# Clustering loop of a two-layer decoder kernel: when the fourth group's distances are multiplied, and which engine adds and spreads the centroid table

### What does this kernel compute?

```python
H, C, HASH_BITS, KM_ITERS = 16, 25, 16, 10        # x is [2, 512, 128]: b = 2, s = 512

def _kmeans_l1(data, n_clusters, iters):          # data: [tokens, 16] of 0.0 and 1.0
    N = data.shape[0]
    init_idx = jnp.linspace(0, N - 1, n_clusters).astype(jnp.int32)
    cent0 = data[init_idx]
    def step(_, cent):
        dist = jnp.sum(jnp.abs(data[:, None, :] - cent[None, :, :]), axis=-1)
        lab = jnp.argmin(dist, axis=1)
        oh = (lab[:, None] == jnp.arange(n_clusters)[None, :]).astype(data.dtype)
        cnt = oh.sum(0)
        new = oh.T @ data / jnp.maximum(cnt, 1)[:, None]
        return jnp.where((cnt > 0)[:, None], new, cent)
    cent = jax.lax.fori_loop(0, iters, step, cent0)
    dist = jnp.sum(jnp.abs(data[:, None, :] - cent[None, :, :]), axis=-1)
    return jnp.argmin(dist, axis=1)

hsh = (jnp.einsum('bhsd,de->bhse', q, R) > 0).astype(x.dtype)
labels = jax.vmap(lambda dd: _kmeans_l1(dd, C, KM_ITERS))(hsh.reshape(b * h, s, HASH_BITS)).reshape(b, h, s)
```

### Which lines change?

Four things are changed in the clustering loop. TensorE makes the late half of the fourth group's distances ahead of the picks, and the early half, as before, behind them and the first group's sums. VectorE adds the two halves of the picked table in one dense operation of 128 x 200 in place, where it did so in four operations of 32 x 200 that wrote into `spread`. ScalarE then spreads the dense table in four copies of 32 x 200, and signals the table; its own order becomes: late copy of the fourth group, late half of the table, spreading. In the centroids, the old centroid is multiplied by the mask of empty clusters in the operation that makes the mask, which now is waited for, and one product is gone. The number of TensorE's products stays as it was.

```diff
--- before.py
+++ after.py
@@ -1088,7 +1088,10 @@
     ins.then_inc(s("means_spread"), 1)
 
 
-def means_distances(pe, m, p, g):
+LATE, EARLY = (1, "means_late"), (0, "means_early")
+
+
+def means_distances(pe, m, p, g, sides=(LATE, EARLY)):
 
     A, s = m.A, m.sem
     spread = A["spread"].rearrange("p (b pair n) -> p b pair n", b=B, pair=PAIRS)
@@ -1098,7 +1101,7 @@
         pe.wait_ge(s("means_table"), p.count(1, 1))
     if p.turn is not None or p.n * GB + g >= RING:
         pe.wait_ge(s("means_added"), p.count(GB, g + 1 - p.behind(g)))
-    for late, signal in ((1, "means_late"), (0, "means_early")):
+    for late, signal in sides:
         out = m.bank[2 + 2 * p.place(g) + late]
         for four in range(QUADS):
             ins = pe.matmul(out[:, four * 4 * CL:(four + 1) * 4 * CL], code[:, 2 * four + late, t], spread[:, p.b, 2 * four + late, :],
@@ -1132,10 +1135,11 @@
         means_sums(pe, m, Pass(p.turn, p.n - 1), GB - 1)
     means_distances(pe, m, p, 1)
     means_distances(pe, m, p, 2)
+    means_distances(pe, m, p, 3, (LATE,))
     if not last:
         means_pick(pe, m, p.next())
         means_sums(pe, m, p, 0)
-    means_distances(pe, m, p, 3)
+    means_distances(pe, m, p, 3, (EARLY,))
     if not last:
         means_sums(pe, m, p, 1)
         means_distances(pe, m, p.next(), 0)
@@ -1181,6 +1185,18 @@
     act.activation(A["later"][:, p.b * TABLE:(p.b + 1) * TABLE], m.bank[1][:, TABLE:2 * TABLE], ACT.Copy).then_inc(s("means_bits"), 1)
 
 
+def means_spread_table(act, m, p):
+
+    A, s = m.A, m.sem
+    table = A["later"].rearrange("p (b late four c) -> p b four late c", b=B, late=2, four=QUADS)[:, p.b]
+    spread = A["spread"].rearrange("p (b four late j c) -> p b four late j c", b=B, four=QUADS, late=2, j=4)
+    act.wait_ge(s("means_table_summed"), p.count(1, 1))
+    for j in range(4):
+        r = slice(32 * j, 32 * (j + 1))
+        ins = act.activation(spread[r, p.b, :, :, j, :], table[r], ACT.Copy)
+    ins.then_inc(s("means_table"), 1)
+
+
 def means_pass_scalar(act, m, p):
 
     first, last = p.turn is None and p.n == 0, p.turn is None and p.n > 0
@@ -1190,23 +1206,19 @@
     means_late(act, m, p, 2)
     if not last:
         means_both(act, m, p.next())
-        means_later(act, m, p.next())
     means_late(act, m, p, 3)
     if not last:
+        means_later(act, m, p.next())
+        means_spread_table(act, m, p.next())
         means_late(act, m, p.next(), 0)
 
 
 def means_table(dve, own, m, p):
 
     A, s = m.A, m.sem
-    early = m.bank[1][:, 0:TABLE].rearrange("p (late four c) -> p four late c", late=2, four=QUADS)
-    later = A["later"].rearrange("p (b late four c) -> p b four late c", b=B, late=2, four=QUADS)[:, p.b]
-    spread = A["spread"].rearrange("p (b four late j c) -> p b four late j c", b=B, four=QUADS, late=2, j=4)
+    half = slice(p.b * TABLE, (p.b + 1) * TABLE)
     dve.wait_ge(s("means_bits"), p.count(1, 1))
-    for j in range(4):
-        r = slice(32 * j, 32 * (j + 1))
-        ins = dve.tensor_tensor(spread[r, p.b, :, :, j, :], early[r], later[r], ALU.add)
-    ins.then_inc(s("means_table"), 1)
+    dve.tensor_tensor(A["later"][:, half], m.bank[1][:, 0:TABLE], A["later"][:, half], ALU.add).then_inc(s("means_table_summed"), 1)
 
 
 def means_add(dve, m, p, g):
@@ -1250,7 +1262,7 @@
     own(dve.tensor_tensor(A["sum_cnt"].rearrange("p (what hg c) -> p hg what c", what=2, hg=HG), pref[:, :, :, 0:CL],
                           pref[:, :, :, 1:], ALU.subtract))
     cent = A["cent"].rearrange("p (b n) -> p b n", b=B)[:, p.b]
-    dve.tensor_scalar(A["empty"], A["cnt"], 0.0, None, ALU.is_equal)
+    own(dve.scalar_tensor_tensor(out=A["empty"], in0=A["cnt"], scalar=0.0, in1=cent, op0=ALU.is_equal, op1=ALU.mult))
     own(dve.tensor_scalar(A["cnt"], A["cnt"], 1.0, None, ALU.max))
     own(dve.reciprocal(A["inv"], A["cnt"]))
 
@@ -1259,10 +1271,9 @@
     own(dve.tensor_tensor(A["low_inv"], A["top_inv"], A["cnt"], ALU.mult))
     dve.tensor_tensor(A["quo"], A["top_inv"], A["sum"], ALU.mult)
     own(dve.scalar_tensor_tensor(out=A["low_inv"], in0=A["low_inv"], scalar=-1.0, in1=A["inv"], op0=ALU.add, op1=ALU.mult))
-    dve.tensor_tensor(cent, cent, A["empty"], ALU.mult)
     own(dve.tensor_tensor(A["low_inv"], A["low_inv"], A["sum"], ALU.mult))
     own(dve.tensor_tensor(A["quo"], A["quo"], A["low_inv"], ALU.subtract))
-    dve.tensor_tensor(cent, cent, A["quo"], ALU.add).then_inc(s("means_centroids"), 1)
+    dve.tensor_tensor(cent, A["empty"], A["quo"], ALU.add).then_inc(s("means_centroids"), 1)
 
 
 def means_pass_vector(dve, own, m, p):
@@ -1295,6 +1306,7 @@
     act.wait_ge(s("clus_hash_tokens"), 2)
     means_both(act, m, Pass(None, 0))
     means_later(act, m, Pass(None, 0))
+    means_spread_table(act, m, Pass(None, 0))
     means_late(act, m, Pass(None, 0), 0)
     means_pass_scalar(act, m, Pass(None, 0))
     with act.Fori(0, TURNS) as turn:
@@ -1355,7 +1367,7 @@
     clus_vector2(dve, own, m)
 
 
-MEANS_OWN = 2 * 10
+MEANS_OWN = 2 * 11
```

### Where does the old version spend its time?

How to read it: one execution, slowest core, us unless ns; L and a number is a source line. 1 busy time by engine, 2 the same in 40 slices (tenths; PEclk the granted TensorE clock), 3 DMA queues, 4 the chain that set the end, 5 groups by cost and what they waited for, 6 DMA issues and landing times.

```text
span 1435.9 us, 16433 instructions
## 1 busy us (share of the span) xinstructions
PE 943.5 (66%) x5653; PEld 602.9 (42%) x5653; DVE 945.2 (66%) x2331; ACT 397.8 (28%) x821; POOL 159.2 (11%) x183
## 2 busy tenths in 40 slices
PE   5730542001424568888888875589998899999778
PEld 2310211000211357877787752332225455555445
DVE  3989863864468378988988888958834345544322
ACT  4300001000012212222222213317754555554222
POOL 3000112000000661000000032000001000000153
PEclk9865776555555666887887776579998999999789
DMA  3000002002000013000000015000008000000020
GB/s 117 1 0 0 0 0 23 0 11 35 1 0 1 1 45 44 0 0 0 0 0 0 0 16 66 19 7 9 9 3 226 0 1 1 0 1 0 6 67 16
DMA packets 38407, 26.06 MB, mean 18 GB/s; under 512 B 14415, under 2 KB 34319, under 8 KB 38227
## 3 DMA queue, kind: packets, MB, share of 16 engines
q1 hardware_dynamic: 37139, 23.84, 8.0%
q0 software_dynamic: 1216, 1.59, 0.4%
HBM read 17.71 MB, written 5.73 MB: 16 GB/s over the span
## 4 chain that ended last, share of the span: by engine, by line
PE 43%; DVE 36%; issue 7%; ACT 7%; POOL 3%; DMA 3%; POOLq 0%; DVEq 0%; SPq 0%; ACTq 0%
PE banks L1104 9%; PE banks L1912 4%; PE banks L1940 2%; DVE arena L1229 2%; PE banks L1550 2%; PE banks L1087 2%; DVE arena L632 2%; PE banks L1477 2%; PE banks L2260 2%; DVE arena L396 2%; DVE arena L1711 2%; PE banks L1950 2%; DVE arena L1710 2%; PE banks L587 1%; DVE arena L1219 1%
## 5 line engine op out<-in xcount | busy, mean ns | idle before, releaser
L1104 PE MATMUL banks<-arena 128*128 128x100 f32 x1408 | 228.8, 335 | 4.7 <-DVE arena L1219 2.4
L1104 PEld LDWEIGHTS banks<-arena 128*128 128x128 f32 x1408 | 217.1, 245 | 8.6 <-DVE arena L1208 4.1
L2055 DVE TENSOR_REDUCE arena<-banks 128x1 f32<-128x589 f32 x64 | 49.4, 771 | 112.4 <-PE banks L1913 112.3
L587 PE MATMUL banks<-arena 32*32 32x1 f32 x152 | 19.8, 197 | 136.2 <-DVE arena L671 136.2
L1229 DVE TENSOR_TENSOR_SCAN arena<-arena 128x400 f32<-128x400 f32 x88 | 89.9, 1021 | 3.0
L115 POOL TENSOR_TENSOR rstd<-rstd,minus_half 128x8 f32<-128x8 f32 x7 | 11.6, 1653 | 700.2 <-DVE rstd L103 524.5
L1736 DVE TENSOR_REDUCE arena<-banks 128x2 f32<-128x1024 f32 x64 | 75.3, 1220 | 20.6 <-PE banks L1477 20.6
L1152 ACT ACTIVATE arena<-banks 128x400 f32<-128x400 f32 x88 | 44.4, 504 | 156.4 <-PE banks L1104 153.9
L1661 ACT ACTIVATE arena<-banks 128x512 f32<-128x512 f32 x128 | 67.0, 604 | 29.1 <-PE banks L1533 28.9
L587 PEld LDWEIGHTS banks<-arena 32*32 32x32 f32 x152 | 13.4, 135 | 143.4 <-issue 111.1
L1912 PE MATMUL banks<-arena 128*128 128x512 f32 x128 | 68.3, 615 | 6.6 <-ACT arena L1981 5.6
(11 more groups left out here) (458 smaller groups left out, 1917.2 us busy)
## 6 DMA issues: line engine op xcount, KB each, us to landing
w_m<-in_L_ffn_W_dram SPq DMA_DIRECT2D x2, 2048.0 KB, 11.8
arena<-in_L_ffn_W_dram SPq DMA_DIRECT2D x8, 256.0 KB, 5.7
clus_parts<-arena SPq DMA_DIRECT2D x1, 1536.0 KB, 5.2
w_m<-clus_parts SPq DMA_DIRECT2D x12, 128.0 KB
arena<-clus_parts SPq DMA_DIRECT2D x12, 128.0 KB
w_xWkv<-in_L_xattn_Wkv_dram SPq DMA_DIRECT2D x1, 1024.0 KB
arena<-moe_sorted SPq DMA_DIRECT2D x1, 967.5 KB, 7.0
moe_sorted<-arena SPq DMA_DIRECT2D x1, 960.0 KB, 9.3
```

Source lines behind the costliest of these rows:

```text
L1104: ins = pe.matmul(out[:, four * 4 * CL:(four + 1) * 4 * CL], code[:, 2 * four + late, t], spread[:, p.b, 2 * four + late, :], start=True, ...
L2055: own(dve.tensor_reduce(A["max"][:, u:u + 1], flat[u % 2], AX.X, ALU.max))
```

### How long did it take before?

| | |
|---|---|
| time, median of 3 | 1436.53 us (1425.33 to 1439.64) |
| profiled execution, its time | 1437.65 us |
| profiled execution, its span | 1435.9 us, mean granted TensorE clock 0.772 |
| the loop's distance products (L1104, 1408 of them) | from 518.4 to 838.9 us |
| from 560 to 828 us (268 us): busy | TensorE 229.04, VectorE 234.82, ScalarE 67.40, GpSimd 0.00 us; granted clock 0.81 |

### What happened to the run time?

The kernel now needs 3.1% less time.

| | before | after |
|---|---|---|
| time, median | 1432.99 us (6 runs, 1425.33 to 1439.64) | 1389.59 us (6 runs, 1387.76 to 1390.84) |
| ratio to before, 95% interval | | 0.9693 (0.967 to 0.9716) |
| span of the profiled execution | 1435.9 us | 1386.4 us |
| mean granted clock of the span | 0.772 | 0.806 |

The change takes 43 us off, 3.1%. That is more than the range of the prediction allowed (down to 1402 us). Nearly all of it lies in the loop: from the first to the last distance product it was 518.4 to 839.0 us and is 517.1 to 790.8 us, which is 320.6 against 273.7 us. All that is outside the loop differs by 2.6 us. These two are of the profiled executions, which took 1437.65 and 1388.13 us: the one before lies 4.7 us above its median and the one after 1.5 us under, so they differ by more than the medians do.

The account below looks back on a forecast made before the run. The prediction took VectorE as the loop's bound, with 0.7 to 1.5 us saved per pass; at 1.15 us, 20 passes give 23 us, so 1436.5 - 23 = 1413.5 us, between 1402 and 1428 us.

Parts of the forecast that it names:

- VectorE sets the pace of a pass, and the four table additions stand in its way: Loop: VectorE paces the 13.78 us pass; the four table additions take 1.49 us, and any cut comes off the pass.
- The 0.45 us: Loop pass: VectorE's only idle time, ahead of the four table additions, claimed as 0.45 us of 13.78 us.
- The dense addition costs what one of the four did: Table addition on VectorE: one dense 128x200 operation takes 0.37 us, which removes 1.1 us from each pass.
- The spreading on ScalarE is hidden: Behind VectorE's addition: spreading takes about four times 0.34 us, covered by TensorE's 1.5 us idle ahead of the last sums.
- the forecast that they would start about where they did: Next pass's first distance products: start about where they do now, while their add is due 0.7 to 1.5 us earlier.
- The centroid operations come out even: Centroids: one product less and one wait more, for no net change in time.
- The late half ahead of the picks delays them by up to 0.4 us, unless the clock stays up: Ahead of the picks: 1.0 us of products against 0.60 us idle; delay up to 0.4 us, gone if the clock falls less.
- A shorter idle gap ahead of the last sums keeps the clock up: TensorE's gap about halved, so the clock falls less than to 0.70, where 32 products took 5.4 us, not 4.1.
- the best case of 1.5 us: Loop: the most one pass was forecast to save, beside 0.7 us at worst and 1.15 us used.
- the sum: Loop: forecast saving of 1.15 us a pass, 23 us over 20 passes, taken from 1436.5 us.
- The gap ahead of the picks stays short: TensorE ahead of the picks: idle time taken as 0.60 us, from the one profiled pass.
- A slower end, with TensorE as the bound through a longer chain of picks, addition and spreading: Loop: the chain holds back the next distances, 0.5 us more in each pass, ending at 1447 us; slower had chance 0.05.

### Why the prediction had the direction but came out 24 us too slow

The main cause of the outcome is twofold, and each half is measured. VectorE's work in a pass of the loop got shorter by 1.2 us, and TensorE's granted clock stopped falling (for the stretch from 560 to 780 us it rose from 0.81 to 1.00), which is worth another 1.1 us a pass. The mean of the last 17 full passes of the loop was 14.40 us before. With VectorE's work as before, but TensorE's idle gaps closed by the split (the fourth group's late half made ahead of the picks) and by useless products ahead of the last sums, it was 13.34 us, at a granted clock of 1.00 in place of 0.81. With the whole change it was 12.12 us. These steps of 1.06 and 1.22 us, carried over to all 20 looping passes, make 21 and 24 us, together 46 of the 47 us that the loop gained in the profiled executions; the whole kernel gained 43 by the medians (1432.99 to 1389.59 us, ratio 0.9693, 0.967 to 0.9716). By whole-kernel medians the two halves come out as 16 and 27 us (the kernel with the gaps closed and VectorE's work as before took 1416.15 us, beside 1432.14 for the kernel before), so their sizes are known to some 5 us only.

- **VectorE sets the pace of a pass, and the four table additions stand in its way: right where the clock is high.** With VectorE's work of before and a full clock, passes took 13.3 us for 12.6 to 12.7 us of VectorE's busy time. Not so at a low clock: in the four slowest passes of the kernel before (15.7 to 16.2 us at 0.67 to 0.70) VectorE waited up to 1.73 us for TensorE's distances, and the prediction had no such passes. After, VectorE went from the second group's marks to the table's addition in 0.03 us, and from there to the next add in 0.29 us, where it had taken 1.52 us. The 0.45 us was not VectorE's only idle time, as the prediction had it, but the longest piece: it was busy 12.67 of the 13.78 us of that pass.
- **The dense addition costs what one of the four did: right.** 128x200 elements took 0.37 us, and 32x200 had taken 0.36. The Trainium skill, on the page "VectorE: DVE Perf Modes", section "The TRN2 errata — SBUF-src ops pay a fixed extra latency per instruction", has the time of an fp32 two-operand operation as (N + 151) cycles at 0.96 GHz with N the elements in a partition. By that formula the estimate for N = 200 is 0.366 us, and the trace agrees with 0.37.
- **The spreading on ScalarE is hidden: right.** The four copies took 1.53 us, where four times 0.34 was forecast, and the next distances still began 2.5 us ahead of the add that closes the pass. They began 9.60 us behind the pass's first add, where it had been 10.09, so the forecast that they would start about where they did was 0.5 us on the safe side.
- **The centroid operations come out even: right.** From the first to the last of them it was 3.37 us and is 3.41.
- **The late half ahead of the picks delays them by up to 0.4 us, unless the clock stays up: did not happen.** At full clock it was over before the centroids were written, and TensorE still waited 0.94 us for ScalarE there.
- **A shorter idle gap ahead of the last sums keeps the clock up: half right, and the term was mis-sized.** This is the step that failed. It gave the clock at most 0.4 us in a pass (the best case of 1.5 us beside the 1.1 us of the shorter addition), because it took one pass, of 13.78 us at a clock of 0.88, for all of them. The 268 us around that pass ran at 0.81, and that number stood in the table of the kernel before: other passes took 14.3 to 14.7 us at 0.77 to 0.85, and four 15.7 to 16.2 us at 0.67 to 0.70. The mean pass was 14.40 us, so the sum started 0.6 us in each pass too low. The gain in the mean was 2.28 us, where the sum had 1.15 in the middle and 1.5 as the best case.
- **The gap ahead of the picks stays short: the second half of the miss.** When the first products of a pass run at full clock they are done early, and TensorE idles ahead of the picks, where the prediction had counted on 0.60 us. In the kernel before, this gap was 1.81 to 1.94 us in three passes from 560 to 780 us, and the clock then stayed low for 10, 14 and 17 us. The changed kernel with the fourth group's distances made as a whole again (the table's move and the shorter centroids alone) took 1420.65 us (ratio 0.992, 0.9897 to 0.9944): it closed the gap ahead of the last sums, but left up to 1.96 us ahead of the picks, and every third pass fell to 0.50 for some 14 us. The kernel before with nothing but the late half made ahead of the picks took 1424.21 us (0.9943, 0.9917 to 0.9969) and left 1.5 to 1.8 us ahead of the last sums. So the parts alone gave 13 and 9 us, and together 43. With the table's move and, in place of the split, 1 us of useless products ahead of the picks the kernel took 1392.53 us (0.9731, 0.9709 to 0.9753). That shows that it is filling the gap which pays, not having the fourth group's late half ready early; to that at most the remaining 3 us can be put down.
- **A slower end, with TensorE as the bound through a longer chain of picks, addition and spreading: did not come.** But TensorE at a low clock is what held up the kernel where useless products filled one gap and the other stayed open. The kernel before with 1 us of them ahead of the last sums only took 1444.77 us (1.0065, 1.0039 to 1.0092): the clock still fell after 1.8 us of idle time ahead of the picks, and TensorE carried more work at the low clock.

Not run apart were the spreading on ScalarE, the dense addition on VectorE, and the one operation less in the centroids; the step of 1.22 us holds them all, and the 1.23 us between the two spacings of the table's addition (1.52 and 0.29 us) leaves nothing for the centroids. Useless products in both gaps of the kernel before, with no part of the change, were not run either.

### What carries over to other kernels?

Before a term is taken from one pass of a loop, look at the length and the granted clock of all its passes; where they differ while the pacing engine's busy time does not, the mean is what counts, and the difference is a second gain or loss of its own. Where a loop has several idle gaps of TensorE, the clock gives back its full worth only when the last long one is closed (closing one of two raised it from 0.81 to 0.84 or 0.88, closing both to 1.00), so that two parts that look like 1% each or less can be 3% together. Useless products in a gap are a cheap experiment for whether the clock matters, but every long gap has to be filled or closed in some way, as with one filled and the other open the kernel was slower.

### What did the runs show of the hardware?

In the 220 us from 560 to 780 us of each profiled kernel the clock fell 37 times in all: 13 before, 13 with the late half ahead of the picks alone, 5 with the table's move alone, 6 with useless products ahead of the last sums alone. Every fall came about the end of an idle gap of TensorE of 1.44 to 1.96 us, from 0.6 us before to 2 us after it. In the three kernels whose longest gap was 1.06 to 1.14 us (the changed one, and the two in which useless products closed the second gap) it never fell in these 220 us. A long gap wasn't always followed by a fall: with the table's move alone gaps of 1.93 us at 603.3 us and 1.84 us at 615.6 us were alike, and only the second was. After a fall the clock stayed low for 3 to 4 us (20 of the 37) or for 7 to 17 us, with TensorE busy nearly all the time in the long ones (11.89 of 12.00 us in one such stretch at 0.50). Which gap it was made a difference: of the 23 falls at the gap ahead of the last sums none lasted over 7 us, and of the 14 at the gap ahead of the picks all but one (7 us) lasted 10 to 17 us. Why some gaps brought no fall, and why the stretches differ, stays open.

In windows of a fall or ahead of it the granted clock was 0.50 or 1.00, which are the levels of 1.2 and 2.4 GHz. The Trainium skill, on the page "TensorE: Matmul & The Clock Gate", section "Part 1: The HAM clock gate (the "warmup" mystery)", has the same two states, half and full clock, set by how busy the array has been recently. The traces agree with both levels, and the products show them too: a group of 16 took 2.03 us at 1.00 and 3.74 us at 0.50. On what sets the level they agree only in part, as from 762 to 778 us of the kernel before the clock stayed at 0.50 with TensorE busy for 15.89 of 16.00 us.
